# Cross-attention and expert layer on eight cores: store and read order of the shifted rows, w1 loaded in two halves, and new instruction orders on every engine

## The chip, the cores and the metric

The kernel runs on all 8 NeuronCores of one Trainium2 chip. The batch of 64 sequences is split into eight, so each core runs the same program on its own eight sequences and no core waits for another. The metric is the device time in microseconds of the slowest core.

## The reference

```python
x = x + xattn(layernorm(x), ctx, ctx, mask, w_q, w_k, w_v, w_p, w_o, b_u, b_v)   # x, ctx: 64 x 64 x 128
x = x + ffn(layernorm(x), Wg, bg, W1, b1, W2, b2)
# xattn, 16 heads of 8: relative positions
ac = einsum('bhtd,bhsd->bhts', q + b_u, k)
bd = left_shift(einsum('bhtd,hmd->bhtm', q + b_v, pe @ w_p))   # row t is shifted by its own number
attn = softmax(where(mask, (ac + bd) / sqrt(8), -inf));  out = (attn @ v) @ w_o
# ffn: 8 experts of 128 x 128, all computed, the one of the largest gate logit is taken
idx = argmax(softmax(x @ Wg + bg))
h = gelu(x @ W1[e] + b1[e]);  y = h @ W2[e] + b2[e];  out = y[idx]
```

## The kernel before, in words

A core's 512 rows are four tiles of 128 rows (two sequences each). The attention runs over eight units: unit u is tile u // 2 and one half of the heads (eight of them), 128 rows by 512 scores. The experts run over eight chunks, `CHUNKS`: a tile and four of the eight experts.

Every engine has an order list written out by hand (`PE_ORDER`, `DVE_ORDER`, `ACT_ORDER`, `POOL_ORDER`, `SP_ORDER`), and works it off from front to back; semaphores hold an item until its inputs are there. An item that waits holds everything behind it on its engine. The items that matter here:

- SP first issues the loads: x in three parts (tile 0, tile 1, tiles 2 and 3), k_in, mask, late (w_v, w_o and others), b12. The ScalarE queue issues front and posn. Then follows `SP_ORDER`.
- stats1, root1, ln1 (VectorE, GpSimd, VectorE): layer normalization of one part of x. xT is its transpose on TensorE, xTe the copy out of PSUM by ScalarE. q (line 494) multiplies by w_q; qv and qu add b_v and b_u on ScalarE.
- pos and pblk: the projected positions. G (line 516) is the unit's position product, four 32-row parts of the array, two of them for each unit; gm (line 388, VectorE) masks it and writes it to `g_sb`. Two PSUM places alternate, so G u waits for gm u - 2.
- store u (line 228, SP) writes `g_sb` of unit u to DRAM with a row pitch of 528 floats; shift u (line 236, SP, two DMAs) reads it back with a pitch that is one float shorter, so that each row is shifted. The result is `bd`. A shift waits for its store to land, a store for its gm.
- k (line 498) and kblk (four copies on ScalarE), v (line 504) and val.
- S (lines 531 and 538) is the score product with the mask; add (line 406, VectorE) adds `bd` and takes the maximum of each row and head; sub (line 295, GpSimd) subtracts it; exp (line 343, ScalarE); T (line 553) transposes four blocks, pT copies them; PV (lines 566 and 572) multiplies by the values and sums; rden, att (VectorE), proj (line 578), x1, bn2, aggr2, root2, ln2.
- x2T (line 583) and its copy x2e; gate (line 586); top, key, first, oh (VectorE) find the expert; ohT (line 590) and its copy ohe; U (line 603) is the first expert product, pick (line 614) adds the bias and refuses the experts that were not chosen; gelu (ScalarE); Y (line 628) is the second product; y adds x1, and SP stores the tile. x2T, gate and ohT share one PSUM bank, so each waits until the one before was read.
- GpSimd has mask (needed by S), bias and block (the operands of pick) ahead of the first sub.
- warm, fill6, fill7 (lines 467, 471, 475) are dummy matmuls of 128 x 512 in bf16, so many as the list says.

UNITS maps units to the groups that one store and one shift carry; each is one unit.

Of the kernel before, what the change touches and what calls it, by code (L numbers as in the profile page):

```python
# [61 lines left out]
]  # L62
ACT_ORDER = [
    ("xTe", 0), ("qv", 0), ("xTe", 1), ("qu", 0), ("qu", 1), ("qv", 1), ("kblk", 0), ("xTe", 2), ("qv", 2),
    ("kblk", 1), ("qu", 2), ("kblk", 2), ("kblk", 3), ("val", 0), ("exp", 0), ("exp", 1), ("pT", 0), ("pT", 1),
    ("exp", 2), ("pT", 2), ("exp", 3), ("pT", 3), ("exp", 4), ("x2e", 0), ("exp", 5), ("pT", 4), ("pT", 5),
    ("exp", 6), ("exp", 7), ("ohe", 0), ("x2e", 1), ("pT", 6), ("pT", 7), ("gelu", 0), ("ohe", 1), ("gelu", 1),
    ("x2e", 2), ("gelu", 2), ("gelu", 3), ("ohe", 2), ("x2e", 3), ("gelu", 4), ("ohe", 3), ("gelu", 5), ("gelu", 6),
    ("gelu", 7),
]  # L70
# [627 lines left out]
```

## Time and profile before

| | us |
|---|---|
| median of two timed runs | 63.29 (63.25 to 63.34) |
| profiled execution | 63.49 |
| span of its slowest core | 61.7 |
| spans of all eight cores | 59.5 to 61.7 |
| TensorE matmul busy, slowest core | 55.9 (91%) |
| VectorE busy | 33.2 (54%) |
| ScalarE busy | 24.8 (40%) |
| GpSimd busy | 23.8 (39%) |

The time of an execution is longer than the span, which runs from the first to the last instruction of a core. A busy TensorE counts dummy matmuls too: there are 48 of them, 23 at line 467, 16 at line 471 and 9 at line 475.

### The profile page before, as it was taken

What the parts mean: (1) busy time and instruction counts of PE and PEld (TensorE: products, weight loads), DVE (VectorE), ACT (ScalarE), POOL (GpSimd) and SP (SyncE); (2) the same over time, 40 slices, a digit from 0 to 9 for tenths busy, and PEclk for the clock granted to TensorE, in tenths of its full rate; (3) what the DMA queues carried; (4) which work ended last, traced back from release to release, by engine and by line L of the source; (5) the groups of instructions that cost most, each with busy time, mean ns of one, the idle gap of its engine ahead of it and who ended that gap; (6) DMA issues with size and microseconds to landing.
All of it is one profiled execution on the core that took longest, in us unless ns stands there. A gap on an engine that the chain in (4) does not pass through costs nothing.

```text
span 61.7 us, 1727 instructions; the slowest of 8 cores (59.5 to 61.7 us)
## 1 busy us (share of the span) xinstructions
PE 55.9 (91%) x618; PEld 38.7 (63%) x618; DVE 33.2 (54%) x207; ACT 24.8 (40%) x50; POOL 23.8 (39%) x37
## 2 busy tenths in 40 slices
PE   3999509999999999999999989999999999999950
PEld 1235206454473335647457469989899999999930
DVE  0072097781839597405996999985764810500110
ACT  0900403819643044552542078239948114044300
POOL 6963038888991638620095154600300300000000
PEclk9999999999999999999999999999999999999999
DMA  0668771359897987988680000000000010020101
GB/s 0 202 136 201 173 292 76 133 218 348 138 201 208 334 227 181 296 202 157 159 304 23 0 5 11 5 0 0 11 0 0 0 43 0 0 53 0 33 9 43
DMA packets 4696, 6.82 MB, mean 111 GB/s; under 512 B 752, under 2 KB 2256, under 8 KB 4688
## 3 DMA queue, kind: packets, MB, share of 16 engines
q1 hardware_dynamic: 4400, 6.45, 37.6%
q10 hardware_dynamic: 288, 0.27, 1.4%
q8 instruction: 5, 0.08, 0.5%
q14 instruction: 3, 0.02, 0.1%
HBM read 4.29 MB, written 2.42 MB: 109 GB/s over the span
## 4 chain that ended last, share of the span: by engine, by line
PE 80%; DMA 10%; DVE 3%; ACT 1%; SPq 1%; issue 1%
PE ps L603 13%; PE ps L628 12%; DMA x_in<-in_x 10%; PE ps L538 8%; PE ps L553 7%; PE ps L471 6%; PE ps L516 6%; PE ps L566 4%; PE ps L467 4%; PE ps L475 3%; PE ps L614 3%; PE ps L572 3%; PE ps L531 3%; PE ps L504 2%; PE ps L498 1%; SPq L213 1%
## 5 line engine op out<-in xcount | busy, mean ns | idle before, releaser
L295 POOL TENSOR_TENSOR sc<-sc,top_s 128x512 f32<-128x512 f32 x8 | 8.3, 1042 | 11.5 <-DVE top_s L406 11.5
L406 DVE CUSTOM_DVE_ANT_0 sc<-ps,bd 128x64 f32<-128x64 f32 x64 | 10.0, 220 | 1.0 <-DMA bd<-shifted_rows 0.4
L603 PE MATMUL ps<-x2T,w 128*128 128x128 f32 x64 | 9.0, 283 | 0.0
L467 PE MATMUL ps<-warm 128*128 128x512 bf16 x23 | 8.1, 489 | 1.0 <-POOL warm L244 1.0
L628 PE MATMUL ps<-w,hm 128*128 128x128 f32 x64 | 8.6, 280 | 0.0
L603 PEld LDWEIGHTS ps<-x2T,w 128*128 128x128 f32 x64 | 7.8, 192 | 0.2
L628 PEld LDWEIGHTS ps<-w,hm 128*128 128x128 f32 x64 | 7.8, 192 | 0.0
L388 DVE TENSOR_TENSOR g_sb<-ps,po 128x512 f32<-128x512 f32 x8 | 5.3, 689 | 3.4 <-PE ps L516 3.4
L343 ACT ACTIVATE sc<-sc 128x512 f32<-128x512 f32 x8 | 5.0, 625 | 5.3 <-POOL sc L295 5.3
L346 ACT ACTIVATE probT<-ps 128x512 f32<-128x512 f32 x8 | 4.7, 596 | 4.7 <-PE ps L553 4.7
L467 PEld LDWEIGHTS ps<-warm 128*128 128x128 bf16 x23 | 2.6, 122 | 5.2 <-issue 3.8
L410 DVE RECIPROCAL rden<-ps 128x128 f32<-128x128 f32 x4 | 3.8, 956 | 3.6 <-PE ps L572 3.5
L406 DVE DVE_READ_ACCUMULATOR2_ANT top_s<- 128x1 f32 x64 | 5.3, 83 | 0.2 <-issue 0.2
L300 POOL TENSOR_TENSOR rstd<-vare,mhalf 128x1 f32<-128x1 f32 x4 | 2.2, 552 | 8.2 <-DVE vare L427 8.1
L538 PE MATMUL ps<-kblk,qu 32*64 32x256 f32 x64 | 5.3, 400 | 0.0
L357 ACT ACTIVATE hm<-ps 128x512 f32<-128x512 f32 x8 | 4.7, 596 | 1.2 <-PE ps L614 1.2
L553 PE MATMUL ps<-fr,sc 128*128 128x128 f32 x32 | 4.9, 280 | 0.1
L471 PE MATMUL ps<-warm 128*128 128x512 bf16 x16 | 4.5, 382 | 0.0
L553 PEld LDWEIGHTS ps<-fr,sc 128*128 128x128 f32 x32 | 3.6, 141 | 1.3 <-issue 0.8
L369 DVE BATCH_NORM_STATS2 stats<-x_in 128x6 f32<-128x128 f32 x4 | 1.1, 290 | 5.9 <-DMA x_in<-in_x 5.9
L516 PE MATMUL ps<-pblk,qv 32*128 32x256 f32 x32 | 4.1, 423 | 0.0
L453 DVE TENSOR_TENSOR y<-ps,x 128x128 f32<-128x128 f32 x4 | 1.2, 289 | 5.3 <-PE ps L630 5.3
(84 smaller groups left out, 82.9 us busy)
## 6 DMA issues: line engine op xcount, KB each, us to landing
shifted_rows<-g_sb SPq DMA_DIRECT2D x8, 264.0 KB, 2.9
bd<-shifted_rows SPq DMA_DIRECT2D x16, 128.0 KB, 3.5
w<-in_w SPq DMA_DIRECT2D x2, 512.0 KB, 6.7
k_in<-in_kin SPq DMA_DIRECT2D x1, 320.0 KB, 6.8
out<-y SPq DMA_DIRECT2D x4, 64.0 KB, 1.5
lt<-in_late SPq DMA_DIRECT2D x1, 176.0 KB, 6.4
fr<-in_front ACTq DMA_DIRECT2D x1, 131.0 KB, 2.7
x_in<-in_x SPq DMA_DIRECT2D x2, 64.0 KB, 2.6
```

Of the source, the lines that this page charges most:

```text
L295: pool.tensor_tensor(sc[:, u, :, :], sc[:, u, :, :], top_s[:, u, :].unsqueeze(2).broadcast_to([128, HU, T]), ALU.subtract)\
L343: act.activation(sc[:, u, :, :], sc[:, u, :, :], ACT.Exp, scale=SCALE).then_inc(S["prob"], 1)
L346: act.activation(probT[:, u, :, :], turn_ps[u % 2].rearrange("p (q t) -> p q t", q=4), ACT.Copy)\
L388: dve.tensor_tensor(g_sb[:, u, 0:W].rearrange("p (g h c) -> p g h c", g=2, h=HG), g_ps[u % 2].rearrange("p g (h c) -> p g h c", h=HG), rea ...
L406: dve.tensor_tensor_reduce(sc[:, u, h, :], bank[:, at:at + T], bd[:, u, T * h:T * h + T], 1.0, -3.0e38, ALU.add, ALU.max, top_s[:, u, h:h ...
L467: pe.matmul(warm_ps, warm[:], warm[:].unsqueeze(1).broadcast_to([128, 4, 128]), start=True, stop=True)
L471: pe.matmul(ps[:, 6, :], warm[:], warm[:].unsqueeze(1).broadcast_to([128, 4, 128]), start=True, stop=True)
L516: last = pe.matmul(ps[:, g, 0:W // 2], qv[rows, 128 * t:128 * t + 128], pblk[rows, :, :].rearrange("p h c -> p (h c)"), start=True, stop=True)
L538: last = pe.matmul(ps[64 * bp:64 * bp + 64, g, 0:W // 2], qu[rows, T * b:T * b + T], kblk[rows, b, :, :].rearrange("p h j -> p (h j)"), st ...
L553: last = pe.transpose(turn_ps[u % 2][:, 128 * q:128 * q + 128], flat[:, 128 * q:128 * q + 128], ident)
L603: pe.matmul(hid_ps[n % 4][:, at:at + cols], w1[:, e * D:(e + 1) * D], x2T[:, t0:t1, :].rearrange("k t c -> k (t c)"), start=(e == e0), sto ...
L628: pe.matmul(y_ps[t % 2], hm[:, t, e, :], w2[:, e * D:(e + 1) * D], start=(e == 0), stop=False)
```

## The change

UNITS becomes READS, with one unit per read as before. The store is issued for each unit, and the order of SP alternates stores and reads from the third store on. w1 is loaded in two halves: experts 0 to 3 behind the inputs, experts 4 to 7 and then w2 after a wait for the last read to land. CHUNKS 1 and 2 change places: the first four experts of tile 1 come ahead of the last four of tile 0. The orders of all engines are new. The dummy matmuls become 55: 22 at line 467's item, 27 of fill6, 6 of fill7.

```diff
 PE_ORDER = [
-    ("warm", 13), ("xT", 0), ("pos", 0), ("warm", 1), ("q", 0), ("xT", 1), ("G", 0), ("G", 1), ("warm", 1),
-    ("q", 1), ("k", 0), ("xT", 2), ("G", 2), ("G", 3), ("warm", 2), ("q", 2), ("warm", 3), ("G", 4), ("G", 5),
-    ("warm", 3), ("G", 6), ("v", 0), ("G", 7), ("S", 0), ("fill6", 2), ("S", 1), ("fill6", 5), ("S", 2),
-    ("fill6", 3), ("S", 3), ("fill6", 1), ("T", 0), ("fill6", 3), ("T", 1), ("S", 4), ("fill6", 2), ("PV", 0),
-    ("T", 2), ("fill7", 5), ("proj", 0), ("S", 5), ("T", 3), ("fill7", 4), ("PV", 1), ("S", 6), ("S", 7), ("T", 4),
-    ("x2T", 0), ("proj", 1), ("gate", 0), ("T", 5), ("U", 0), ("PV", 2), ("U", 1), ("T", 6), ("ohT", 0), ("T", 7),
-    ("x2T", 1), ("pick", 0), ("pick", 1), ("proj", 2), ("gate", 1), ("U", 2), ("PV", 3), ("U", 3), ("ohT", 1),
...
+    ("warm", 11), ("warm", 1), ("xT", 0), ("pos", 0), ("warm", 2), ("q", 0), ("xT", 1), ("warm", 2), ("G", 0),
+    ("warm", 1), ("q", 1), ("G", 1), ("warm", 5), ("xT", 2), ("G", 2), ("G", 3), ("q", 2), ("v", 0), ("G", 4),
+    ("G", 5), ("k", 0), ("G", 6), ("fill6", 1), ("G", 7), ("fill6", 10), ("S", 0), ("S", 1), ("fill6", 4), ("S", 2),
+    ("fill6", 3), ("S", 3), ("fill6", 4), ("T", 0), ("T", 1), ("S", 4), ("fill6", 5), ("S", 5), ("PV", 0), ("T", 2),
+    ("S", 6), ("fill7", 4), ("proj", 0), ("T", 3), ("fill7", 1), ("T", 4), ("PV", 1), ("fill7", 1), ("T", 5),
+    ("S", 7), ("x2T", 0), ("proj", 1), ("T", 6), ("gate", 0), ("U", 0), ("PV", 2), ("T", 7), ("ohT", 0),
+    ("pick", 0), ("x2T", 1), ("proj", 2), ("gate", 1), ("U", 1), ("PV", 3), ("Y", 0), ("ohT", 1), ("U", 2),
...
 DVE_ORDER = [
-    ("stats1", 0), ("stats1", 1), ("ln1", 0), ("stats1", 2), ("pblk", 0), ("ln1", 1), ("ln1", 2), ("gm", 0),
...
+    ("stats1", 0), ("stats1", 1), ("ln1", 0), ("ln1", 1), ("pblk", 0), ("stats1", 2), ("gm", 0), ("ln1", 2),
+    ("gm", 1), ("gm", 2), ("gm", 3), ("gm", 4), ("gm", 5), ("gm", 6), ("gm", 7), ("add", 0), ("add", 1), ("any", 0),
+    ("add", 2), ("add", 3), ("add", 4), ("rden", 0), ("att", 0), ("add", 5), ("x1", 0), ("bn2", 0), ("aggr2", 0),
+    ("add", 6), ("rden", 1), ("ln2", 0), ("att", 1), ("add", 7), ("x1", 1), ("top", 0), ("key", 0), ("bn2", 1),
+    ("first", 0), ("aggr2", 1), ("oh", 0), ("rden", 2), ("ln2", 1), ("att", 2), ("x1", 2), ("top", 1), ("key", 1),
...
 SP_ORDER = [
-    ("load", 0), ("store", 0), ("store", 1), ("store", 2), ("store", 3), ("shift", 0), ("shift", 1), ("shift", 2),
-    ("store", 4), ("store", 5), ("shift", 3), ("store", 6), ("shift", 4), ("store", 7), ("shift", 5), ("shift", 6),
-    ("shift", 7), ("load", 1),
+    ("load", 0), ("store", 0), ("store", 1), ("store", 2), ("shift", 0), ("store", 3), ("shift", 1), ("store", 4),
+    ("shift", 2), ("store", 5), ("shift", 3), ("store", 6), ("shift", 4), ("store", 7), ("shift", 5), ("shift", 6),
+    ("shift", 7), ("load", 1), ("load", 2),
 ]
...
                 if what == "load":
-                    dst, src, done = ((w1, w1_in, "w1_in"), (w2, w2_in, "w2_in"))[n]
-                    sp.dma_start(dst[:], src).then_inc(S[done], 16)
+                    if n:
+                        sp.wait_ge(S[f"bd{len(READS) - 1}"], 32)
+                    half = slice(E * D // 2 * n, E * D // 2 * (n + 1))
+                    if n < 2:
+                        sp.dma_start(w1[:, half], w1_in[:, half]).then_inc(S[f"w1_in{n}"], 16)
+                    else:
+                        sp.dma_start(w2[:], w2_in).then_inc(S["w2_in"], 16)
                     continue
...
                     t0, t1, e0, e1 = CHUNKS[n]
                     cols = 128 * (t1 - t0)
-                    pe.wait_ge(S["w1_in"], 16)
+                    pe.wait_ge(S[f"w1_in{e0 // 4}"], 16)
```

On ScalarE, qu 0 now stands ahead of xTe 1, val ahead of the four kblk, qu 2 behind exp 0. On GpSimd, bias stands ahead of mask.

## Rows read from the trace of the kernel before

**Rows 1.** The spans of the cores, with the mean granted TensorE clock.
```profile
core 6: 61.7 us, clock 1.000
```

**Rows 2.** Core 6, chain of waits: start us, length us, what.
```profile
1.63 6.00 DMA x_in<-in_x
...
10.19 0.32 PE ps L467
...
10.73 0.86 PE ps L498 x2
11.59 0.22 PE ps L483 x2
11.81 1.08 PE ps L516 x8
...
14.51 0.73 PE ps L516 x8
...
16.03 0.70 PE ps L516 x4
...
18.44 0.21 PE ps L531 x2
...
20.59 1.19 PE ps L471 x5
...
28.35 0.59 PE ps L553 x4
...
36.15 0.53 ACT sc L343
...
37.37 0.89 PE ps L603 x8
...
59.36 0.07 PE ps L630
```

**Rows 3.** Core 6, timeline: start us, length us, engine, line, what, idle time before.
```profile
5.88 0.27 PE L483 MATMUL ps<-fr,xn 128*128 128x128 f32 x1
...
9.21 0.33 PE L483 MATMUL ps<-fr,xn 128*128 128x128 f32 x1 [2.20 <-DVE xn L378]
...
9.37 0.60 DVE L378 TENSOR_SCALAR xn<-x_in,mv,rstd 128x128 f32<-128x128 f32 x2 [0.22 <-POOL rstd L255]
...
14.81 2.78 POOL L287 TENSOR_SCALAR pick<-lt 32x1024 bf16<-32x1024 f32 x1 [0.19 <-POOL b_parts L282]
```

**Rows 4.** Core 5, chain of waits.
```profile
0.98 5.73 PE ps L467 x13
...
17.36 0.22 PE ps L531 x2
...
36.29 0.89 PE ps L603 x8
```

**Rows 5.** Core 5, timeline of TensorE.
```profile
6.50 0.35 PE L483 MATMUL ps<-fr,xn 128*128 128x128 f32 x1
...
7.22 0.49 PE L494 MATMUL ps<-xT,fr 128*128 128x128 f32 x2
...
8.17 0.81 PE L516 MATMUL ps<-pblk,qv 32*128 32x256 f32 x8
```

**Rows 6.** Core 6, timeline around ohT 0.
```profile
40.65 0.22 PE L590 MATMUL ps<-ident_h,onehot 128*128 128x128 bf16 x1
...
41.23 0.33 PE L583 MATMUL ps<-fr,xn 128*128 128x128 f32 x1
```

**Rows 7.** Core 0: timeline, and the summary of the instructions on bd.
```profile
5.13 0.27 PE L483 MATMUL ps<-fr,xn 128*128 128x128 f32 x1
...
19.82 0.22 DVE L406 CUSTOM_DVE_ANT_0 sc<-ps,bd 128x64 f32<-128x64 f32 x1 [1.51 <-DMA bd<-shifted_rows]
...
DMA to landing us min/median/max: 2.7/4.1/5.9
```

**Rows 8.** Page of core 6, DMA issues: KB each, median us to landing.
```profile
w<-in_w SPq DMA_DIRECT2D x2, 512.0 KB, 6.7
```

More of the change, by code:

```diff
@@ L37 @@
 L_WV, L_ONES, L_WO, L_WG, L_ORDER, L_OTHERS, L_BG, L_END = 0, 128, 192, 320, 328, 336, 344, 352
-UNITS = [(0, 1), (1, 2), (2, 3), (3, 4), (4, 5), (5, 6), (6, 7), (7, 8)]
 PE_ORDER = [
[6 rows of a table removed]
-    ("x2T", 1), ("pick", 0), ("pick", 1), ("proj", 2), ("gate", 1), ("U", 2), ("PV", 3), ("U", 3), ("ohT", 1),
[3 rows of a table removed]
+    ("warm", 11), ("warm", 1), ("xT", 0), ("pos", 0), ("warm", 2), ("q", 0), ("xT", 1), ("warm", 2), ("G", 0),
[6 rows of a table added]
+    ("x2T", 2), ("pick", 1), ("pick", 2), ("proj", 3), ("gate", 2), ("U", 3), ("U", 4), ("Y", 1), ("pick", 3),
@@ L52 @@
+    ("ohT", 2), ("U", 5), ("x2T", 3), ("Y", 2), ("gate", 3), ("U", 6), ("pick", 4), ("Y", 3), ("pick", 5),
+    ("ohT", 3), ("Y", 4), ("U", 7), ("pick", 6), ("pick", 7), ("Y", 5), ("Y", 6), ("Y", 7),
 ]
 DVE_ORDER = [
-    ("stats1", 0), ("stats1", 1), ("ln1", 0), ("stats1", 2), ("pblk", 0), ("ln1", 1), ("ln1", 2), ("gm", 0),
-    ("any", 0), ("gm", 1), ("gm", 2), ("gm", 3), ("gm", 4), ("gm", 5), ("gm", 6), ("gm", 7), ("add", 0), ("add", 1),
-    ("add", 2), ("add", 3), ("rden", 0), ("att", 0), ("add", 4), ("x1", 0), ("bn2", 0), ("aggr2", 0), ("add", 5),
@@ new lines @@
+    ("add", 6), ("rden", 1), ("ln2", 0), ("att", 1), ("add", 7), ("x1", 1), ("top", 0), ("key", 0), ("bn2", 1),
+    ("first", 0), ("aggr2", 1), ("oh", 0), ("rden", 2), ("ln2", 1), ("att", 2), ("x1", 2), ("top", 1), ("key", 1),
+    ("bn2", 2), ("first", 1), ("oh", 1), ("aggr2", 2), ("rden", 3), ("ln2", 2), ("att", 3), ("x1", 3), ("bn2", 3),
+    ("top", 2), ("aggr2", 3), ("key", 2), ("first", 2), ("ln2", 3), ("oh", 2), ("top", 3), ("key", 3), ("y", 0),
+    ("first", 3), ("oh", 3), ("y", 1), ("y", 2), ("y", 3),
@@ L62 @@
 ]
 ACT_ORDER = [
[L64 to L68, printed above, removed]
@@ L69 @@
-    ("gelu", 7),
+    ("xTe", 0), ("qv", 0), ("qu", 0), ("xTe", 1), ("qu", 1), ("qv", 1), ("xTe", 2), ("qv", 2), ("val", 0),
+    ("kblk", 0), ("kblk", 1), ("kblk", 2), ("kblk", 3), ("exp", 0), ("qu", 2), ("exp", 1), ("pT", 0), ("pT", 1),
+    ("exp", 2), ("exp", 3), ("exp", 4), ("pT", 2), ("pT", 3), ("exp", 5), ("pT", 4), ("pT", 5), ("exp", 6),
+    ("x2e", 0), ("pT", 6), ("exp", 7), ("ohe", 0), ("pT", 7), ("x2e", 1), ("gelu", 0), ("ohe", 1), ("x2e", 2),
+    ("gelu", 1), ("gelu", 2), ("ohe", 2), ("gelu", 3), ("x2e", 3), ("gelu", 4), ("ohe", 3), ("gelu", 5),
@@ L70 @@
+    ("gelu", 6), ("gelu", 7),
 ]
 POOL_ORDER = [
-    ("root1", 0), ("root1", 1), ("root1", 2), ("mask", 0), ("bias", 0), ("block", 0), ("sub", 0), ("sub", 1),
-    ("sub", 2), ("sub", 3), ("sub", 4), ("root2", 0), ("sub", 5), ("sub", 6), ("root2", 1), ("sub", 7),
+    ("root1", 0), ("root1", 1), ("root1", 2), ("bias", 0), ("mask", 0), ("block", 0), ("sub", 0), ("sub", 1),
+    ("sub", 2), ("sub", 3), ("sub", 4), ("sub", 5), ("root2", 0), ("sub", 6), ("sub", 7), ("root2", 1),
     ("root2", 2), ("root2", 3),
@@ L196, in xattn_moe_kernel @@
         warm_ps = ps[:, 7, :]
-        names = """front posn k_in late mask_in b12_in w1_in w2_in out
+        names = """front posn k_in late mask_in b12_in w1_in0 w1_in1 w2_in out
             warm zero_val zero_g zero_oh mhalf mask_f mask_neg query_of ident_h any
@@ L220, in _ @@
                 if what == "load":
[L221 to L222 removed]
+                    if n:
[5 more added lines that the diff above has]
+                        sp.dma_start(w2[:], w2_in).then_inc(S["w2_in"], 16)
                     continue
[L224 removed]
                 if what == "store":
[L226 removed]
+                    sp.wait_ge(S["gm"], n + 1)
                     sp.wait_ge(S["zero_g"], 1)
[L228 to L229 removed]
+                    sp.dma_start(g_dram[n], g_sb[:, n, :]).then_inc(S[f"g_out{n}"], 16)
                 elif what == "shift":
[L231 removed]
+                    first, last = READS[n]
+                    for u in range(first, last):
+                        sp.wait_ge(S[f"g_out{u}"], 16)
                     for bp in range(2):
@@ L235, in _ @@
                                        [[GROW - 1, T], [128 * GROW, last - first], [1, W]])
-                        sp.dma_start(bd[64 * bp:64 * bp + 64, first:last, :], skew).then_inc(S[f"bd{first}"], 16)
+                        sp.dma_start(bd[64 * bp:64 * bp + 64, first:last, :], skew).then_inc(S[f"bd{n}"], 16)
             for n in range(NT):
@@ L401, in _ @@
                     dve.wait_ge(S["S_ps"], u + 1)
-                    group = [a for a, b in UNITS if a <= u < b][0]
+                    group = [g for g, (a, b) in enumerate(READS) if a <= u < b][0]
                     dve.wait_ge(S[f"bd{group}"], 32)
```

10 lines of the change are left out of this document (2 added, 8 removed), and 6 rows, old and new, of tables (DVE_ORDER, PE_ORDER).

## The prediction, made before the changed kernel was run

> **What bounds the kernel now.** I read the views in this order: the spans of the cores, the chain of waits of two cores, the timeline around the places that the change touches, and the transfers. Core 6 has the longest span, 61.7 us, of 59.5 to 61.7 [rows 1]. The profiled execution took 63.49 us, so 1.8 us lie around the span; the median of the two timed runs is 63.29, so I take 0.2 off every sum made against the profiled execution.
>
> In the chain of core 6 the first large piece is the last part of x, which lands at 7.63; the chain then goes through the statistics and normalization to the second transpose at 9.21, and is TensorE from there to 59.43, with one break at 36 [rows 2, 3]. The reader is to see that the dummy matmuls (lines 467, 471, 475) are part of this chain: once TensorE has no idle time in front of a group of them, each costs its time. Core 5 shows a second kind of core. Its x is in time, but all 13 leading dummies run slowly: its first real transpose starts at 6.50 where core 6 starts at 5.88 [rows 3 to 5]. That is 0.42 us each, the 1.2 GHz level; a dummy costs 0.22 at 2.4 GHz ((1.19 - 0.32) / 4, [rows 2]). The mean granted clock of core 6, whose first ten dummies or so were slow too, reads 1.000 [rows 1], so I take the level from the duration. From the first S to the first U both cores need exactly 18.93 us (18.44 to 37.37, and 17.36 to 36.29) [rows 2, 4], though x came 2 us apart: this stretch already goes by TensorE's own order, and neither the row reads nor VectorE sets its length on these two.
>
> **The front.** The new VectorE order no longer puts the second normalization behind the statistics of the late part of x, so the second transpose and the first G leave the wait for that transfer. What then orders TensorE is its own list. On a core like core 5: twelve leading dummies instead of 13 start xT 0 at 6.08. Position matmul and two dummies stand ahead of q 0, which starts at about 7.1 (old 7.22, when the copy of xT 0 came last). G 0 follows q 0 by 0.95 (7.22 to 8.17, [rows 5]): 8.05. Then G 0 alone, one dummy, q 1, G 1 alone, five dummies, and xT 2.
>
> Here is the term that I weigh most. A pair of G units costs 0.73, one alone costs 0.70 [rows 2]. The old order has three pairs and two single ones, the new order two pairs and four single ones; splitting the pair adds 2 x 0.70 - 0.73, 0.7 us. A rule of the Trainium skill (TensorEngine Tiling (Array Packing), Key Properties) says that changing the tiling mode drains TensorE, which speaks against this edit; by it the sum stays 64.2, and with no price for the split it would be 63.5. By that rule, the trace agrees: the single one costs about what the pair costs.
>
> So xT 2 starts at 8.05 + 0.70 + 0.32 + 0.22 + 0.70 + 1.19 = 11.2 (groups of one and five dummies, and 0.22 for q as for xT, [rows 2]). On the old slow core it started at 11.59. On a new core with late x the last normalization still ends at 9.97 [rows 3], so the late transfer has 1.2 us of cover and stops mattering. From xT 2 to S 0 the old core took 18.44 - 11.59 = 6.85. The change takes eight dummies in three groups out of it (-2.0, priced as 0.32 and 0.22 for each further one) and the wait for G's banks in the pair of 1.08 against 0.73 (-0.35), and puts in k (+0.86) and two groups of one and ten dummies (+0.32, +2.28): 8.0. S 0 starts at **19.2** on a core like core 5. On a core with core 6's clock xT 0 starts at 5.67, q 0 at 6.5, G 0 at 7.45, xT 2 at 10.6 and S 0 at 18.6.
>
> What lies beside it: ScalarE's copies val and kblk (from k's end, near 15.2, with the four kblk of 0.7 each to 17.9) end under the ten dummies. GpSimd does bias before mask and still ends its block work near 19 (it began the 2.78 us piece at 14.81, [rows 3]); the first sub wants it at S 0 + 2.0 = 21.2. Both cost nothing while that cover of 1 to 2 us stands.
>
> **From S 0 to U 0.** Old 18.93. Dummies: 25 in eight groups become 22 in seven, -0.6 by the rows of one and five. The break at 35.84 to 36.67, of which an exp on ScalarE was the last part [rows 2], goes: S and exp run one unit ahead, so T 5 finds its input; proj 1 and gate 0 had run inside it and now count, so -0.5. One more T comes before U 0: +0.6 [rows 2]. T 6 waits for exp 6, which stands behind the copy of T 5 on ScalarE: I get +0.2. Sum 18.6. I followed every wait on the way (T 0 behind exp 0 has 2 us, S 3 behind the second add 0.9, proj 0 behind att 0 1.0, x2T 0 behind ln2 0 0.2): none ends last but the one named.
>
> **From U 0 to the end.** Old 59.43 - 37.37 = 22.06. T 6 leaves (-0.6). New is what stands between ohT 0 and U 1. The old order had T 7 between ohT 0 and the pieces that wait for its copy; the new one has pick 0 right behind ohT 0. ohT's matmul starts at 40.65 and its copy lets the next piece go at 41.23 [rows 6]: 0.5 us bare. Then x2T 1 waits for ln2 1, which VectorE runs behind rden 2 (0.2), and gate 1 for x2T's copy (0.1), with U 1 no longer ahead as filler; ohT 0 itself finds its one-hot rows up to 0.2 late. Together +1.0. Behind it the order holds: each gelu has a Y or U of 0.9 to 1.1 over it. Sum 22.5.
>
> **Sum.** A core like core 5 ends at 19.2 + 18.6 + 22.5 = 60.3, against 59.43 of the old slowest: +0.9 on 63.49, less 0.2: **64.2**. A core with core 6's clock ends at 59.7: 63.6.
>
> **The transfers.** SP issues the same 24 row transfers and one load more, at about 0.6 us each. Store 2 now stands ahead of read 0 and waits for gm 2, which comes behind xT 2 (12.6 on the late core), so read 0 starts at 13.0; then store and read alternate, 1.7 us per unit. With 4.1 us to landing (median of core 0, [rows 7]) reads 0 to 3 land at about 18, 20, 21.7 and 23.4; the adds want them at 20.0, 21.2, 23.0 and 24.2, and TensorE wants those adds about 1 us later still. Halving the early w1 takes 256 KB from in front of the first stores, worth nothing on the path while the reads have this cover. The other half of w1 and w2 wait for the last read, near 29.5; with 6.7 us to landing for a 512 KB load [rows 8] they are in by 38. U 2 and Y 0 run after 43. Cost nothing, cover 5 us. For these landings the lower end is core 0's shortest, 2.7 us, the upper its longest, 5.9 [rows 7]; at the upper end read 1 lands at 22, the second add ends at 23.2, and S 3 starts just then, so even that costs 0 to 0.3.
>
> **Rivals.**
> No change: no core lifts its clock as late as core 5, and the slowest is like core 6. 63.6, between 62.9 and 63.9. Against it: two of eight cores in this execution (5 and 7) were late; only core 5's rows are shown.
> Faster: in all cores the clock lifts as early as in core 0, whose first transpose started at 5.13 [rows 7], 0.75 before core 6's, which gives S 0 at 17.8, and the copy behind ohT 0 and ln2 1 turn out to be covered, which takes 1.0 off the tail. End at 58.0, time 61.9. For it: the second transpose and G really leave the wait for x. Against: the longest of eight cores counts, and seven more dummies (55 for 48) cost 1.5 us wherever TensorE is dense, which it is.
> Slower, by the reads: alternating puts reads among stores, and if a read then takes 2 us more than core 0's longest, the second add starts at 24, S 3, S 4 and all behind shift by over 1 us: 65.1 or more. It decides from a landing of read 1 later than 22.3. For it: core 0 waited 1.51 us for just this transfer in the old kernel [rows 7]. Against: w1's half and one store fewer stand ahead of it.
>
> **Numbers.** Chances: my forecast 0.52, no change 0.22, faster 0.08, slower by the reads 0.18. The two middle cases lie between 62.9 and 64.9 (forecast's own range 63.4 to 64.9: the split pair from 0 to 0.7, the waits of the tail from 0.4 to 1.5); the range 62.9 to 65.0 leaves out the rest. Within 2% (62.02 to 64.56), which is about what a measurement of this kernel can tell from no change, lie most of the forecast and all of the second case: 0.64. Faster 0.08, slower 0.28 (the reads, and the upper end of the forecast).
>
> **What would show it.** Right: the slowest core of the new profile is one with slow leading dummies, not one with late x; xT 2 near 11.2 and S 0 near 19.2 there; 18.6 us from S 0 to U 0; a gap between ohT 0 and pick 0. Wrong: S 0 before 17.9 on the slowest core; idle time of VectorE or TensorE that ends with a row read; or G 0 alone costing much less than 0.7. Any of the last three moves the time by half a microsecond or more.

## The result, and the profile after

| | us | 95% interval of the ratio to before |
|---|---|---|
| changed kernel, median of 13 executions | 63.95 (63.53 to 64.06) | 1.0114 (1.0076 to 1.0152) |
| kernel before, median of 12 executions beside it | 64.45 (62.72 to 64.72) | |

The two numbers point in opposite directions, and that is the main finding of this case. In many executions of the kernel before, the granted clock of a single core, or of a few, falls for a few microseconds, and such an execution takes about 64.5 us; the ratio leaves those out (and the few others that took over 1.5% more than the fastest) and so compares executions in which no core's clock fell. Measured that way the change costs 1.1%. Measured over everything that the kernel before does, the changed kernel is faster: by half a microsecond of the median, by 0.2 us of the mean (63.90 for 64.08). None of its executions has a fall. The profile of before that the prediction started from was taken in an execution without one, and by their times (63.25 and 63.34) so were the two timed runs.

The page of the changed kernel (the slowest core, 5; the profiled execution took 63.88 us). Lines of code are 5 higher than before from the SP program on.

```profile
span 62.1 us, 1742 instructions; the slowest of 8 cores (61.0 to 62.1 us)
PE 58.2 (94%) x625; PEld 39.6 (64%) x625; DVE 33.3 (54%) x207; ACT 24.9 (40%) x50; POOL 23.8 (38%) x37
...
PE 93%; ACT 1%; issue 1%; DVE 0%; POOL 0%; POOLq 0%
...
L472 PE MATMUL ps<-warm 128*128 128x512 bf16 x22 | 8.1, 518 | 1.0 <-POOL warm L249 1.0
...
L476 PE MATMUL ps<-warm 128*128 128x512 bf16 x27 | 6.9, 381 | 0.0
...
shifted_rows<-g_sb SPq DMA_DIRECT2D x8, 264.0 KB, 4.1
bd<-shifted_rows SPq DMA_DIRECT2D x16, 128.0 KB, 3.9
```

TensorE's busy time rose by 2.3 us, from 55.9 to 58.2, and the chain of this core is TensorE from first to last (93%). The same core's chain of waits (start, length, what), to be read against core 5 of before [rows 4, 5]:

```profile
0.98 5.30 PE ps L472 x12
6.28 0.21 PE ps L488
...
7.20 0.22 PE ps L499 x2
...
7.96 0.63 PE ps L521 x4
...
9.13 0.63 PE ps L521 x4
9.76 1.19 PE ps L472 x5
10.95 0.22 PE ps L488 x2
...
16.88 2.27 PE ps L476 x10
19.15 0.21 PE ps L536 x2
...
37.30 0.99 PE ps L608 x8
...
59.71 0.07 PE ps L635
```

The leading dummies are again 0.44 us each here (5.30 / 12; before, 5.73 / 13), so its clock lifts late, xT 2 is at 10.95, S 0 at 19.15, the first U at 37.30 and the last Y ends at 59.78. Its timeline around ohT (start, length, engine, line, what, idle time before) shows the gap that the order leaves behind ohT 0, and a smaller one ahead of gate 1:

```profile
39.77 0.22 PE L595 MATMUL ps<-ident_h,onehot 128*128 128x128 bf16 x1
40.35 0.40 PE L619 MATMUL ps<-ohT,pick 128*128 128x128 bf16 x4 [0.37 <-ACT ohT L358]
...
41.41 0.36 PE L591 MATMUL ps<-lt,x2T 128*128 128x8 f32 x2 [0.16 <-ACT x2T L355]
```

Other cores finish at the same time for other reasons. In core 0 the chain still starts with the late part of x, as in core 6 of before [rows 2]. Here the row of its chain and, in the second block, its timeline:

```profile
1.63 5.77 DMA x_in<-in_x
```

```profile
9.15 1.28 DVE L383 TENSOR_SCALAR xn<-x_in,mv,rstd 128x128 f32<-128x128 f32 x2 [0.22 <-POOL rstd L260]
...
9.20 0.39 POOL L275 CAST part_hi<-b 96x256 bf16<-96x256 f32 x1
9.68 0.67 POOL L277 TENSOR_TENSOR rest<-b,part_hi 96x256 f32<-96x256 f32 x1
...
10.48 0.44 PE L488 MATMUL ps<-fr,xn 128*128 128x128 f32 x2 [0.57 <-DVE xn L383]
```

TensorE waits 0.57 us for ln1 2, the normalization of the late tiles 2 and 3, whose two instructions took 1.28 us where core 6 of before took 0.60 [rows 3]. Core 1 is held by a row read of 6.52 us:

```profile
14.83 6.52 DMA bd<-shifted_rows
```

From the timelines of five cores, in us (start of each item; "end" is the end of the last Y):

| core | held by | xT 2 | S 0 | U 0 | end |
|---|---|---|---|---|---|
| 5 | late lift of the clock | 10.78 | 19.08 | 37.16 | 59.76 |
| 0 | late x | 10.48 | 19.06 | 37.14 | 59.75 |
| 6 | late x | 10.45 | 19.03 | 37.11 | 59.72 |
| 1 | a row read at S 3 | 10.42 | 18.64 | 37.15 | 59.76 |
| 7 | TensorE's own order | 9.75 | 17.96 | 36.04 | 58.65 |

(A timeline starts an item up to 0.2 us ahead of the chain, when its first instruction overlaps the one before.) Three different causes end within 0.04 us of each other. That is the likely reason why taking away one of them moves nothing below.

### The profile page after: what moved, and what is told of

Read it like the earlier page. It is cut to its first block, busy times and chain, and to the rows that moved or that the text cites. A ratio compares the mean times of both kernels' runs of the same rounds, so it can differ in the third digit from the quotient of the medians.

```text
span 62.1 us, 1742 instructions; the slowest of 8 cores (61.0 to 62.1 us)
## 1 busy us (share of the span) xinstructions
PE 58.2 (94%) x625; PEld 39.6 (64%) x625; DVE 33.3 (54%) x207; ACT 24.9 (40%) x50; POOL 23.8 (38%) x37
## 4 chain that ended last, share of the span: by engine, by line
PE 93%; ACT 1%; issue 1%; DVE 0%; POOL 0%; POOLq 0%
PE ps L472 12%; PE ps L608 12%; PE ps L633 12%; PE ps L476 10%; PE ps L543 8%; PE ps L558 6%; PE ps L521 6%; PE ps L571 4%; PE ps L619 3%; PE ps L577 3%; PE ps L536 3%; PE ps L480 2%; PE ps L509 2%; PE ps L499 2%; PE ps L503 2%; PE ps L591 1%
## 5 line engine op out<-in xcount | busy, mean ns | idle before, releaser
L300 POOL TENSOR_TENSOR sc<-sc,top_s 128x512 f32<-128x512 f32 x8 | 8.3, 1043 | 11.4 <-DVE top_s L411 11.2
L472 PE MATMUL ps<-warm 128*128 128x512 bf16 x22 | 8.1, 518 | 1.0 <-POOL warm L249 1.0
L476 PE MATMUL ps<-warm 128*128 128x512 bf16 x27 | 6.9, 381 | 0.0
L472 PEld LDWEIGHTS ps<-warm 128*128 128x128 bf16 x22 | 2.6, 130 | 4.8 <-issue 3.4
L476 PEld LDWEIGHTS ps<-warm 128*128 128x128 bf16 x27 | 2.2, 98 | 4.1 <-issue 2.2
```

The source lines that it names most:

```text
L300: pool.tensor_tensor(sc[:, u, :, :], sc[:, u, :, :], top_s[:, u, :].unsqueeze(2).broadcast_to([128, HU, T]), ALU.subtract)\
L472: pe.matmul(warm_ps, warm[:], warm[:].unsqueeze(1).broadcast_to([128, 4, 128]), start=True, stop=True)
L476: pe.matmul(ps[:, 6, :], warm[:], warm[:].unsqueeze(1).broadcast_to([128, 4, 128]), start=True, stop=True)
```

## The experiments

The experiments were measured in four series, each with the kernel before beside it on the same chip. The ratios are to it, from executions without a fall of the clock unless said. "Falls" counts executions in which at least one core's mean granted clock lies at 0.973 or lower. Over the four series the kernel before was run 89 times:

| | executions of before | with a fall | median without | median with |
|---|---|---|---|---|
| first series | 23 | 12 | 63.06 | 64.60 |
| second | 18 | 9 | 63.29 | 64.37 |
| third | 29 | 18 | 63.33 | 64.48 |
| fourth | 19 | 11 | 63.35 | 64.71 |

In all 50 executions with a fall, a core whose clock fell is the slowest. It is one core in 37 of the 50, two in 9, three or four in the other 4, and they change from one execution to the next; every core had its turn. By the medians an execution with a fall takes 1.1 to 1.5 us more. Over all 89 the median is 64.27 and the mean 64.06.

### Before, once more (e0_before_again)

No edit.

> The kernel before once more, to see what its slowest core does when an execution takes 64.5 us and not 63.3. Theory A (late x): the slowest core has the last part of x landing later than the 7.63 us of the first trace, near 8.7, and its chain runs from there through TensorE, with 51.8 us from landing to the last matmul. Theory B (row reads): the slowest core waits for a row read ahead of its second add, S 0 to U 0 is then longer than 18.93 us, near 20. Theory C (clock): the slowest core has leading dummies at the slow level and nothing else; that gave 60.6 us and can't give 64.5.

Measured: 64.35 us (62.78 to 65.07, 12 executions), ratio 0.999 (0.9936 to 1.0045), 7 falls in 12. So the spread belongs to the kernel and is there whenever it is run. The profile was taken in an execution without a fall (62.78 us), so it shows none of the three theories; the clocks of the other executions (0.973 or lower on the slowest core in 7 of them) point to a fourth, which f1_gap_filled tests.

### Only VectorE's order in front (e1_ln)

```diff
 DVE_ORDER = [
-    ("stats1", 0), ("stats1", 1), ("ln1", 0), ("stats1", 2), ("pblk", 0), ("ln1", 1), ("ln1", 2), ("gm", 0),
+    ("stats1", 0), ("stats1", 1), ("ln1", 0), ("ln1", 1), ("pblk", 0), ("stats1", 2), ("gm", 0), ("ln1", 2),
```

> The kernel before with one edit: on VectorE the second normalization and pblk stand ahead of the statistics of the late part of x, and the third normalization behind gm 0. Theory A: the second transpose starts near 6.8 and not at 9.2, but xT 2 still waits for the third normalization, near 10, against 11.6: 1.0 to 1.6 us faster than before. Theory B: the stores start earlier too while the reads stay as slow, so the adds wait for them and the time falls by less than 0.5 us.

Measured: 62.89 us (62.71 to 63.88, 12), ratio 0.9975 (0.9936 to 1.0014), no fall in 12. It is 1.4 us under the 64.25 that the kernel before had over all its executions in this series, and only a quarter of a per cent under those without a fall, which is not clear of no difference. The gain is the falls. Theory A had the starts right (xT 1 at 6.91, xT 2 at 9.81 below) and the gain over all executions, but not its reason. Core 6 of its profile, timeline; the first two rows are xT 0 and xT 1:

```profile
5.94 0.27 PE L483 MATMUL ps<-fr,xn 128*128 128x128 f32 x1
...
6.91 0.27 PE L483 MATMUL ps<-fr,xn 128*128 128x128 f32 x1
...
9.15 0.60 DVE L378 TENSOR_SCALAR xn<-x_in,mv,rstd 128x128 f32<-128x128 f32 x2 [0.18 <-POOL rstd L255]
...
22.69 0.29 PE L531 MATMUL ps<-mask_neg,query_of 64*128 64x256 bf16 x2 [0.40 <-DVE top_s L406]
```

xT 1 no longer stands behind the late x and follows xT 0 by 0.97 us (it was 3.33 on core 6 of before, with 2.20 of it idle [rows 3]). The last row shows what is late next: S 3 waits 0.40 for an add, before which VectorE had waited 1.41 us for a row read.

### Only the transfers (e2_transfers)

```diff
 SP_ORDER = [
-    ("load", 0), ("store", 0), ("store", 1), ("store", 2), ("store", 3), ("shift", 0), ("shift", 1), ("shift", 2),
...
+    ("load", 0), ("store", 0), ("store", 1), ("store", 2), ("shift", 0), ("store", 3), ("shift", 1), ("store", 4),
...
-                    dst, src, done = ((w1, w1_in, "w1_in"), (w2, w2_in, "w2_in"))[n]
...
+                    half = slice(E * D // 2 * n, E * D // 2 * (n + 1))
```

> The kernel before with the transfers of the change alone: stores and reads alternate, w1 in two halves, w2 and the second half behind the last read; all engine orders as before. Theory A: same time as before within 0.3 us, since the slowest core waits for x and not for a read. Theory B: 0.5 to 1.3 us faster, and the waits of VectorE for row reads go.

Measured: 64.63 us (63.79 to 65.03, 6), 5 falls in 6; the ratio of 1.0208 (1.0124 to 1.0291) sets mostly executions with a fall against ones without, and says nothing of the transfers. What this run gave is the one trace of before's instruction order with a fall in it. Core 7 (mean clock 0.973), the row of xT 1 in its timeline and then, in the second block, stretches of time (us: length, busy time and instructions of PE, PEld, DVE, ACT, POOL; granted clock; share of the DMA engines; GB/s):

```profile
9.23 0.33 PE L488 MATMUL ps<-fr,xn 128*128 128x128 f32 x1 [2.90 <-DVE xn L383]
```

```profile
7.00:9.20 2.20, 0.00 (x0) 0.00 (x0) 1.47 (x7) 0.00 (x0) 0.54 (x1) 1.00 0.57 200
9.20:11.00 1.80, 1.76 (x13) 1.21 (x14) 1.36 (x4) 0.73 (x3) 1.57 (x6) 0.89 0.02 8
11.00:13.00 2.00, 2.00 (x8) 0.62 (x6) 0.99 (x4) 0.92 (x3) 1.77 (x4) 0.50 0.41 151
13.00:15.00 2.00, 2.00 (x13) 1.04 (x14) 0.89 (x2) 0.48 (x2) 1.62 (x5) 0.75 0.31 119
15.00:17.00 2.00, 2.00 (x15) 0.71 (x12) 1.03 (x3) 1.92 (x5) 2.00 (x1) 1.00 0.58 188
```

TensorE does nothing for 2.90 us ahead of xT 1, because tile 1's normalization stands behind the statistics of the late x. Through the idle time the clock reads 1.00; the stretch from 9.20 shows 0.89, the next one 0.50, which is the 1.2 GHz level, the one from 13.00 shows 0.75, and from 15.00 the clock is back. The two k products, 0.86 us before [rows 2], take 1.71 here. The core ends its last Y at 60.60, 1.2 us behind core 6 of before. Its idle time was the longest of the eight: the other cores waited 1.91 us or less ahead of xT 1 and kept their clock.

The Trainium skill (TensorE: Matmul & The Clock Gate, "Why this matters for your kernels") asks for no long idle time of TensorE between bursts of matmuls, lest its clock drop back to the lower level. By that rule, the trace agrees: the drop follows the idle time.

### All orders, transfers as before (e3_orders)

```diff
 SP_ORDER = [
-    ("load", 0), ("store", 0), ("store", 1), ("store", 2), ("shift", 0), ("store", 3), ("shift", 1), ("store", 4),
...
+    ("load", 0), ("store", 0), ("store", 1), ("store", 2), ("store", 3), ("shift", 0), ("shift", 1), ("shift", 2),
```

(From the changed kernel; w1 is one load again.)

> The changed kernel with the transfers of before: stores 0 to 3, then reads 0 to 2, w1 whole behind the inputs, w2 behind the reads without a wait. Theory A: as the changed kernel within 0.3 us. Theory B: 0.5 to 1.3 us slower than the changed kernel, with VectorE waiting for read 1.

Measured: 63.94 us (63.59 to 64.01, 6), ratio 1.0128 (1.0077 to 1.0179), no falls in 6. That is the whole result of the change without its transfers: the orders carry both the loss and the absence of falls.

### The gap filled with dummies, nothing else (f1_gap_filled)

```diff
-    ("warm", 13), ("xT", 0), ("pos", 0), ("warm", 1), ("q", 0), ("xT", 1), ("G", 0), ("G", 1), ("warm", 1),
+    ("warm", 13), ("xT", 0), ("pos", 0), ("warm", 1), ("q", 0), ("warm", 6), ("xT", 1), ("G", 0), ("G", 1), ("warm", 1),
```

> The kernel before with six more dummy matmuls between q 0 and the second transpose, so in the stretch in which TensorE waits for the late part of x; nothing else. Theory A (the clock falls after that idle stretch and this is what lifts most executions of before from 63.1 to 64.5 us): no core shows a granted clock of 0.973 any more, all executions lie between 62.9 and 63.8 us, and the median of all is about 1 us under that of before. Theory B (something else makes the 64.5): the two levels stay as in before, or six dummies cost their 1.3 us on every core.

Measured: 63.72 us (63.20 to 64.13, 12), ratio 1.0092 (1.0048 to 1.0136), no fall in 12, against 9 in 18 of the kernel before beside it. This separates cause from company: VectorE's order is the old one, only the idle time of TensorE is gone, and so are the falls. It also has the price: the six dummies cost 0.4 to 0.6 us in executions that would have had no fall, because on cores with x in time they are longer than the wait.

### The changed kernel with four dummies less ahead of xT 2 (f2_after_four_less)

```diff
-    ("warm", 1), ("q", 1), ("G", 1), ("warm", 5), ("xT", 2), ("G", 2), ("G", 3), ("q", 2), ("v", 0), ("G", 4),
+    ("warm", 1), ("q", 1), ("G", 1), ("warm", 1), ("xT", 2), ("G", 2), ("G", 3), ("q", 2), ("v", 0), ("G", 4),
```

> The changed kernel with one dummy matmul and not five between G 1 and xT 2. If the added dummies cost their time because TensorE is dense there, as the prediction has it: 0.6 to 0.9 us faster than the changed kernel (four at 0.22 us), near 63.1 to 63.3 us. If they only stand where TensorE would wait for the third normalization: no difference, 63.9 us. If the idle time so opened lets the clock fall: a granted clock under 0.99 on some core and single executions over 64.5 us.

Measured: 64.84 us (63.89 to 66.92, 6); 3 falls in 6 (65.47, 65.54, 66.92), 63.89 to 64.20 without, ratio 1.0106 (1.0038 to 1.0174). The four dummies cost nothing where the slowest cores are, since xT 2 waits there for the late x in any case (10.3 to 10.8), and they keep the clock. The first of the three expectations, 0.6 to 0.9 us faster, failed; the other two both came. Core 2 of its profile (clock 0.973), xT 2 in its timeline and, in the second block, stretches of time:

```profile
10.60 0.44 PE L488 MATMUL ps<-fr,xn 128*128 128x128 f32 x2 [1.39 <-DVE xn L383]
```

```profile
10.60:12.00 1.40, 1.40 (x10) 0.82 (x10) 0.83 (x2) 0.38 (x1) 1.26 (x3) 0.84 0.11 39
12.00:15.00 3.00, 3.00 (x34) 2.13 (x34) 1.02 (x2) 0.47 (x1) 2.55 (x8) 0.50 0.69 225
15.00:17.00 2.00, 2.00 (x20) 0.84 (x18) 1.09 (x2) 1.21 (x3) 2.00 (x1) 1.00 0.77 222
```

An idle time of 1.39 us was followed by the same fall, though core 3 of the kernel before kept its clock (1.000) behind one of 2.48, here in its timeline:

```profile
9.16 0.33 PE L483 MATMUL ps<-fr,xn 128*128 128x128 f32 x1 [2.48 <-DVE xn L378]
```

So the length of one idle stretch doesn't decide alone whether a core loses its clock; a longer one makes it possible, and it happens to some cores in some executions.

### G 0 and G 1 as a pair again (f3_after_pair)

```diff
-    ("warm", 11), ("warm", 1), ("xT", 0), ("pos", 0), ("warm", 2), ("q", 0), ("xT", 1), ("warm", 2), ("G", 0),
-    ("warm", 1), ("q", 1), ("G", 1), ("warm", 5), ("xT", 2), ("G", 2), ("G", 3), ("q", 2), ("v", 0), ("G", 4),
+    ("warm", 11), ("warm", 1), ("xT", 0), ("pos", 0), ("warm", 2), ("q", 0), ("xT", 1), ("warm", 2), ("G", 0), ("G", 1),
+    ("warm", 1), ("q", 1), ("warm", 5), ("xT", 2), ("G", 2), ("G", 3), ("q", 2), ("v", 0), ("G", 4),
```

> The changed kernel with G 1 right behind G 0, as before the change, and q 1 behind both. If the split pair costs what two single G cost less one pair: 0.5 to 0.7 us faster than the changed kernel, 63.3 us. If the pair's overlap is only apparent in the records: same time, 63.9 us.

Measured: 64.13 us (63.96 to 64.21, 6), ratio 1.0125 (1.0081 to 1.0168), no falls. On cores with x in time xT 2 follows xT 0 by 3.86 us, where it was 4.50 in the changed kernel: the pair saves 0.64. The time doesn't move, because the slowest cores are held by other things. In the timelines, core 6 waits for the last normalization of late x (first row). On core 4 the clock lifts late (xT 0 at 6.08), its second add waits for a row read, and S 3 comes late behind that add (second block). The row of S 3 names qu, but on core 6 S 3 started before the same copy had ended; the last piece of the add ended at 23.40 on core 4, just before S 3:

```profile
10.37 0.44 PE L488 MATMUL ps<-fr,xn 128*128 128x128 f32 x2 [0.87 <-DVE xn L383]
```

```profile
21.82 0.23 DVE L411 CUSTOM_DVE_ANT_0 sc<-ps,bd 128x64 f32<-128x64 f32 x1 [0.51 <-DMA bd<-shifted_rows]
...
23.55 0.28 PE L536 MATMUL ps<-mask_neg,query_of 64*128 64x256 bf16 x2 [0.22 <-ACT qu L330]
```

### ohT 0 ahead of T 7 (f4_after_T7)

```diff
-    ("S", 7), ("x2T", 0), ("proj", 1), ("T", 6), ("gate", 0), ("U", 0), ("PV", 2), ("T", 7), ("ohT", 0),
+    ("S", 7), ("x2T", 0), ("proj", 1), ("T", 6), ("gate", 0), ("U", 0), ("PV", 2), ("ohT", 0), ("T", 7),
```

> The changed kernel with T 7 between ohT 0 and pick 0, as before the change. If the copy of ohT 0 stands bare in the changed kernel: 0.3 to 0.5 us faster than it, 63.5 us, and no idle time ahead of pick 0. If ohT 0 then waits for its one-hot rows instead, 0 to 0.2 us faster.

Measured: 64.00 us (63.75 to 64.36, 6), ratio 1.0119 (1.0060 to 1.0178), no falls. The idle time between ohT 0 and pick 0 is gone, and another stands one item further on, in core 5 of its profile (timeline, pick 0 and x2T 1):

```profile
38.97 0.39 PE L619 MATMUL ps<-ohT,pick 128*128 128x128 bf16 x4
39.58 0.30 PE L588 MATMUL ps<-fr,xn 128*128 128x128 f32 x1 [0.22 <-DVE xn L435]
```

From U 0 to U 1 it is 4.47 us on every core, as in the changed kernel (4.46 to 4.47). So the bare copy has no price of its own: x2T 1 starts 3.50 us behind U 0 either way, here visibly held by VectorE's ln2 1 (L435), and gate 1 then waits for x2T's copy.

### Five dummies less ahead of S 0 (g1_after_fill5)

```diff
-    ("G", 5), ("k", 0), ("G", 6), ("fill6", 1), ("G", 7), ("fill6", 10), ("S", 0), ("S", 1), ("fill6", 4), ("S", 2),
+    ("G", 5), ("k", 0), ("G", 6), ("fill6", 1), ("G", 7), ("fill6", 5), ("S", 0), ("S", 1), ("fill6", 4), ("S", 2),
```

> The changed kernel with five dummy matmuls and not ten between G 7 and S 0. If each costs its time there (copies kblk end near 17.9 and S 0 starts at 19.1): S 0 starts 1.07 us earlier and the kernel is 0.8 to 1.1 us faster than the changed one, near 62.9 us, and TensorE stays dense enough ahead of them that no core shows 0.973. If S 0 then waits for kblk or the adds for row reads: less than 0.5 us.

Measured: 63.77 us (62.96 to 66.11, 12), ratio 1.0026 (0.9982 to 1.0070), 3 falls in 12 (65.87 to 66.11). S 0 came a full 1.0 us earlier, but the nine executions without a fall have a median of 63.60, only 0.35 us under the changed kernel. In the profile cores 0, 1, 4 and 7 came late to S 3 (22.36 to 23.36), behind the second add; on cores 0, 4 and 7 that add had waited 0.48 to 0.81 us for its row read, and on core 1, the latest, TensorE was idle for 1.05 us. Ten dummies ahead of S 0 cover the reads and keep the clock. That it is this idle time that brings the falls back is likely but not shown: no execution with a fall was traced.

### No dummies behind S 0 (g2_after_nofill)

```diff
-    ("G", 5), ("k", 0), ("G", 6), ("fill6", 1), ("G", 7), ("fill6", 10), ("S", 0), ("S", 1), ("fill6", 4), ("S", 2),
-    ("fill6", 3), ("S", 3), ("fill6", 4), ("T", 0), ("T", 1), ("S", 4), ("fill6", 5), ("S", 5), ("PV", 0), ("T", 2),
-    ("S", 6), ("fill7", 4), ("proj", 0), ("T", 3), ("fill7", 1), ("T", 4), ("PV", 1), ("fill7", 1), ("T", 5),
+    ("G", 5), ("k", 0), ("G", 6), ("fill6", 1), ("G", 7), ("fill6", 10), ("S", 0), ("S", 1), ("S", 2),
+    ("S", 3), ("T", 0), ("T", 1), ("S", 4), ("S", 5), ("PV", 0), ("T", 2),
+    ("S", 6), ("proj", 0), ("T", 3), ("T", 4), ("PV", 1), ("T", 5),
```

> The changed kernel without the 22 dummy matmuls behind S 0. They take 5.3 us of TensorE between S 0 and U 0 (18.1 us). Theory: TensorE's list sets the pace there only because of them; without them the adds, the reciprocals and the softmax chain do, and S 0 to U 0 takes 15 to 16.5 us: 1.6 to 3 us faster, unless idle pieces let the clock fall on some core, which then adds about 1.6 us to it. Rival: the row reads hold the adds and nothing is gained.

Measured: 66.03 us (65.82 to 66.70, 7), ratio 1.0433 (1.0332 to 1.0534), a fall in every execution, on seven or all eight cores, so this ratio includes the falls. Core 6 of its profile (clock 0.894), stretches of time:

```profile
20.00:23.00 3.00, 1.50 (x20) 0.46 (x12) 2.57 (x32) 0.90 (x2) 1.30 (x2) 1.00 0.78 222
23.00:26.00 3.00, 3.00 (x20) 1.89 (x18) 2.97 (x32) 1.33 (x3) 1.75 (x2) 0.51 0.79 201
...
32.00:35.00 3.00, 3.00 (x19) 2.24 (x18) 2.20 (x22) 0.63 (x2) 1.04 (x1) 0.50 0.71 160
35.00:38.00 3.00, 3.00 (x61) 2.23 (x63) 1.96 (x17) 1.58 (x4) 1.60 (x2) 0.72 0.15 61
```

TensorE is idle for half of three microseconds and then works at 1.2 GHz for the next thirteen or so. On core 3, the one whose clock held, S 0 to U 0 took 16.0 us instead of 18.1, as the theory had it, and its last Y ended at 57.53. Core 6 ended at 62.19. So the 22 dummies cost 2.1 us of time (of the 5.3 that they run) and are worth more than that as a guard of the clock.

### Pair, and mask ahead of bias (g3_pair_mask)

```diff
-    ("root1", 0), ("root1", 1), ("root1", 2), ("bias", 0), ("mask", 0), ("block", 0), ("sub", 0), ("sub", 1),
+    ("root1", 0), ("root1", 1), ("root1", 2), ("mask", 0), ("bias", 0), ("block", 0), ("sub", 0), ("sub", 1),
```

(On top of f3_after_pair.)

> The kernel with the pair G 0, G 1 put back, and on GpSimd mask ahead of bias as before the change. Theory: the pair alone brought nothing because on cores with late x the last normalization is held up by the bias work of GpSimd (1.28 us for two instructions that take 0.60 without it), so that xT 2 starts 3.06 us behind the landing of x. With mask first the two take 0.60 again, xT 2 starts 2.4 us behind x, and the kernel is 0.4 to 0.6 us faster than the changed one, 63.4 us. Rival: the same 64.1 us as with the pair alone, set by cores whose clock lifts late.

Measured: 63.42 us (63.11 to 64.22, 12), ratio 1.0037 (1.0002 to 1.0072), no fall in 12. The last normalization takes 0.59 to 0.68 us again and the pair's 0.64 is now worth something: together the two edits bring about 0.5 us of the 0.7 that the change had lost, though each alone brings nothing (f3_after_pair, h1_after_mask).

### Mask ahead of bias alone (h1_after_mask)

The same edit on the changed kernel itself.

> The changed kernel with mask ahead of bias on GpSimd, nothing else. Theory: the two instructions of the last normalization take 0.60 us and not 1.28 on every core, xT 2 leaves the late x and starts by TensorE's own list; but cores whose clock lifts late start it at 10.8 anyway and end near 59.7, so the median falls by 0.1 us at most, 63.8 to 63.9 us. Rival: the mask work of GpSimd slows VectorE as much: no change of the 1.28. Rival: late x set the slowest core alone: 0.4 us faster.

Measured: 64.13 us (63.69 to 64.32, 6), ratio 1.0127 (1.0051 to 1.0204), no falls. The last normalization took 0.59 to 0.87 us instead of up to 1.28, and nothing reached the end: the core that ended last was one whose clock lifted late (xT 2 at 10.61), and it waited for a row read besides (core 3, timeline, an add of VectorE):

```profile
21.47 0.22 DVE L411 CUSTOM_DVE_ANT_0 sc<-ps,bd 128x64 f32<-128x64 f32 x1 [0.46 <-DMA bd<-shifted_rows]
```

### The front of e1 with the changed kernel's later orders (g4_front_e1)

```diff
 PE_ORDER = [
-    ("warm", 11), ("warm", 1), ("xT", 0), ("pos", 0), ("warm", 2), ("q", 0), ("xT", 1), ("warm", 2), ("G", 0),
...
+    ("warm", 13), ("xT", 0), ("pos", 0), ("warm", 1), ("q", 0), ("xT", 1), ("G", 0), ("G", 1), ("warm", 1),
...
```

(All items ahead of S 0 on TensorE, and on ScalarE up to exp 1, are in e1's order, GpSimd's list is the old one; from S 0 on, and for the transfers, the changed kernel's.)

> The front up to S 0 of the kernel before with the second normalization moved ahead (eight dummies there, k ahead of xT 2), and from S 0 on the orders of the changed kernel, with its transfers. From the parts: S 0 at 17.6 at the latest, then 18.1 us to U 0 and 22.6 to the end: end at 58.3, 62.5 us, 0.4 us faster than that front with the old orders behind it (62.9). If the row reads come too late for adds that are wanted 1.5 us earlier than in the changed kernel: 63 to 63.5 us, with VectorE waiting for them.

Measured: 63.48 us (62.86 to 65.67, 12), ratio 1.0013 (0.9958 to 1.0068), 1 fall in 12. S 0 starts at 17.73 or earlier, and then S 3 waits for an add behind its row read on six of eight cores; core 0, timeline, the add and S 3:

```profile
20.89 0.23 DVE L591 CUSTOM_DVE_ANT_0 sc<-ps,bd 128x64 f32<-128x64 f32 x1 [1.25 <-DMA bd<-shifted_rows]
...
22.64 0.29 PE L716 MATMUL ps<-mask_neg,query_of 64*128 64x256 bf16 x2 [0.83 <-DVE top_s L591]
```

### VectorE's order with the changed transfers (h2_ln_transfers)

The edit of e1_ln together with that of e2_transfers.

> The kernel before with the second normalization moved ahead and with the transfers of the change (alternating stores and reads, w1 in halves). Beside the moved normalization alone (62.89 us): if the row reads delay its S 3 on some cores (22.5 where 21.8 to 22.0 is TensorE's own time), the alternation takes part of that: 0.1 to 0.4 us faster. If the alternation makes the first reads later, since store and read share the transfer engines: 0.2 to 0.6 us slower, and S 2 or S 3 late on more cores.

Measured: 62.97 us (62.69 to 63.38, 12), ratio 0.9944 (0.9904 to 0.9984), no fall in 12. Beside it the kernel before had a median of 64.47 over all executions and h1_after_mask 64.13. Over all executions this and e1_ln are faster than both kernels. Whether the transfers add to e1's order is open: 0.9944 and 0.9975 have intervals that overlap. They do it no harm that these runs can tell.

## Why the prediction was right or wrong

**The baseline: wrong, and this is the step that decided.** "against 59.43 of the old slowest: +0.9 on 63.49, less 0.2" takes one execution for what the kernel costs. In [rows 3] the 2.20 us of idle time ahead of xT 1 was read only as a wait that goes away. What it also does is put the clock at risk: 50 of 89 executions of before lost it on some core, at 1.1 to 1.5 us each, so that the median over all executions was 64.05 to 64.47 in the four series, and 64.45 beside the changed kernel, not 63.29. The sum has no term for this. The changed kernel had no fall in 14 executions (the profiled one among them). f1_gap_filled (idle time filled, order kept: none in 12), e1_ln (order changed: none in 12), and f2_after_four_less, g1_after_fill5 and g2_after_nofill (idle time let in again: 3 in 6, 3 in 12, 7 in 7) show the cause from both sides, the idle time itself seen in the traces of f2 and g2. The forecast of +0.9 us holds against executions without a fall (+0.7, 1.14% of 63.3); against all of them the sign is the other one. Of the rivals none had this mechanism: "faster" was to come by an earlier lift of the clock and a covered tail, and neither happened.

**The time itself.** Forecast 64.2, measured 63.95, within the range. Part of that is luck: errors inside the front and inside the tail cancel, as said below, and the profiled time would have been the same without the late lift of core 5 on which the forecast rests, since cores held by late x and by a read, both taken to be covered, end level with it.

**The front: right in its end, wrong in its parts.** xT 0 at 6.28 in the chain (6.08 in the timeline, as forecast), S 0 at 19.15 against 19.2. The split pair was priced at 0.7 and cost 0.64: a single G costs 0.63 in the chain, not 0.70, and 0.10 more falls on the first dummy behind the second one. So xT 2 came at 10.95 for 11.2; from there to S 0 it was 8.2 for 8.0, because q 2 and k now stand behind a G and cost 0.63 and 1.06 for 0.43 and 0.86 before. That the single G costs what the pair does is no sign of a drain by itself, as two units side by side would give the same; the 0.10 to 0.20 behind a G is nearer to one. And "the late transfer has 1.2 us of cover and stops mattering" failed: it rested on the last normalization ending at 9.97, as in core 6 of before, with its 0.60 us. It took 1.28 on core 0 and 1.20 on core 5, ended at 10.4, and cores 0, 4 and 6 waited for it. With that falls the forecast that GpSimd's new order costs nothing: the cover was looked for at the first sub, and the conflict was with VectorE at 9.2. On the time this had no effect by itself (h1_after_mask), as a late-lift core ended just then too. Late x and the bias work meet only when b12 has landed by then: in the profile of e3_orders, with w1 loaded whole, GpSimd waited for b12 until 9.54 on core 7, the last normalization there (from 8.96) was nearly done, and it took 0.60. Whether the halves of w1 let b12 land earlier is not tested.

The Trainium skill (SBUF — State Buffer, "Who interferes with whom") says that VectorE and GpSimd share one pair of ports, and that a `tensor_scalar` can want it and then wait for the whole of a GpSimd instruction that came first. By that rule, the trace agrees in kind: on cores 0, 4 and 6 the two instructions ended 0.1 us behind GpSimd's first subtraction (on core 5, 0.1 us behind its second cast), and with mask in bias's place they took 0.59 to 0.87.

**S 0 to U 0: oversized.** Forecast 18.6, measured 18.15 in the chain (19.15 to 37.30). The mis-sized term is "one more T", put at +0.6. A T costs 0.59 behind S or PV and 0.44 behind a dummy or proj, and in the new order more of them stand behind the latter, so seven T take 3.33 us where six took 3.31. In the new chain, T 2 behind PV 0 and T 3 behind proj 0:

```profile
29.76 0.59 PE ps L558 x4
...
32.34 0.44 PE ps L558 x4
```

The +0.2 for a wait of T 6 wasn't there either. Against these the end of the break brought 0.35 and not 0.5 (0.84 less of it, 0.49 more for proj 1, x2T 0 and gate 0), and the other items took 0.1 more.

**The tail: right in sum, its parts only half.** Forecast 22.5 for U 0 to the end, measured 59.78 - 37.30 = 22.5. The gap behind ohT 0 was there as forecast, 0.37 us idle for 0.5, and 0.16 ahead of gate 1 for 0.1. But that is 0.53 of idle time where +1.0 was put for these waits, and the T that leaves took only 0.27 with it (0.88 for two before, 0.61 for one now) where -0.6 was put: the sum came out because the two errors cancel. And f4_after_T7 shows that the first gap isn't a price of its own: covered, it moves to x2T 1.

**The dummies: "each costs its time" is half of it.** In a chain without idle time they do (0.22 us each; five less bring S 0 forward by 1.0 in g1_after_fill5). What was left out is what they are worth: none behind S 0 gives +4.3% by the clock, and fewer ahead of S 0 or xT 2 uncover reads or late x, and falls come with it.

**The transfers: right for the time, short on the reads.** e3_orders gives the result of the change without them. The reads are the bound that is next, though: core 1 of the changed kernel was held by one of 6.52 us, above the 5.9 that was taken for the upper end [rows 7], waited 0.37 us at S 3 for it, and ended level with the others. On core 3 one took 6.64. With S 0 earlier (g1_after_fill5, g4_front_e1) they hold most cores. The rival "slower by the reads" was a bound of equal height, not the cause.

**What would show it.** That the slowest core "is one with slow leading dummies, not one with late x" held by 0.01 us, which is no confirmation: three kinds of core end together.

**Where the loss of 1.1% sits.** The only part of the change that is shown to pay is the second normalization moved ahead of the late statistics. e1_ln has it alone at 62.89; e3_orders, with all the other orders on top, is at 63.94 in the same series. The pair and GpSimd's order together are 0.5 us of that (g3_pair_mask); the rest isn't divided. The change bought a guarded clock twice, by VectorE's order and by more dummies. With the old order of TensorE, e1_ln shows no fall in 12 without the second; in the new one, where k no longer stands ahead of xT 2, four of the dummies there are needed (f2_after_four_less).

## What to carry to other kernels

Before taking a profile as the baseline, compare the granted clock of every core over many executions: a kernel whose median is above its best executions by 2% may be losing the clock of one core at a time. Price an idle stretch of TensorE twice, as waiting time and as the chance that the clock falls behind it, and remove it by moving what it waits for ahead of late work rather than by dummies, which cost their time in every execution. Where several causes end within a tenth of a microsecond, undoing one shows nothing; undo them in pairs, and look at the cores one by one.
